# Second attention: half of the add into x moves from VectorE to ScalarE and GpSimd

## The diff under test

For tiles 0 to 5 DVE adds only the second column half of the product to x. ACT scales the first half by the gate into one of two new buffers, one step later, and GpSimd adds that buffer to x behind its low part of the values. For tiles 6 and 7 DVE adds both halves, the second one first. The wait of DVE on its own denominator sum goes by a semaphore shared by several stages.

```diff
+        DIRECT = B - 2
+        leading = [c.sb(f"leading{i}", [P, D]) for i in range(2)]
+        led = c.sem("e_led")
...
                 pool.tensor_tensor(value_low(j), raw_values[j][:], f32(value_high(j)), ALU.subtract).then_inc(v_lo, 1)
+                t = b - 2
+                if 0 <= t < DIRECT:
+                    pool.wait_ge(led, t + 1)
+                    pool.wait_ge(x_part, t + 1)
+                    pool.tensor_tensor(g.x[:, t, :], g.x[:, t, :], leading[t % 2][:], ALU.add).then_inc(x_done, 1)
...
                     act.copy(value_high(j), raw_values[j][:]).then_inc(v_hi, 1)
+                    t = b - 3
+                    if 0 <= t < DIRECT:
+                        act.wait_ge(x_part, t + 1)
+                        act.activation(leading[t % 2][:], output(t % 2)[:, 0:D], ACT.Copy,
+                                       scale=g.gates[:, 1:2]).then_inc(led, 1)
...
+            step_done = Chain(dve, g.dve_steps)
+
             def normalise(b, i):
 
                 dve.wait_ge(exp_done, b * 2 + 2)
-                dve.tensor_reduce(paired(den), shifted(i % 2), AX.X, ALU.add).then_inc(den_done, 1)
-                dve.wait_ge(den_done, b + 1)
+                step_done(dve.tensor_reduce(paired(den), shifted(i % 2), AX.X, ALU.add))
...
                 if old:
 
+                    t = b - 2
                     dve.wait_ge(pv_done, b)
-                    rows = g.x[:, b - 2, :]
-                    dve.scalar_tensor_tensor(out=rows, in0=output(i)[:, 0:D], scalar=g.gates[:, 1:2], in1=rows,
+                    rows = g.x[:, t, :]
+                    dve.scalar_tensor_tensor(out=rows, in0=output(i)[:, D:2 * D], scalar=g.gates[:, 1:2], in1=rows,
                                              op0=ALU.mult, op1=ALU.add).then_inc(x_part, 1)
-                    dve.wait_ge(x_part, b - 1)
-                    dve.scalar_tensor_tensor(out=rows, in0=output(i)[:, D:2 * D], scalar=g.gates[:, 1:2], in1=rows,
-                                             op0=ALU.mult, op1=ALU.add).then_inc(x_done, 1)
+                    if t >= DIRECT:
+                        dve.wait_ge(x_part, t + 1)
+                        dve.scalar_tensor_tensor(out=rows, in0=output(i)[:, 0:D], scalar=g.gates[:, 1:2], in1=rows,
+                                                 op0=ALU.mult, op1=ALU.add).then_inc(x_done, 1)
```

More of the change, by code:

```diff
@@ L1275, in attention1 @@
         v_hi, v_lo = c.sem("e_vhi"), c.sem("e_vlo")
+        DIRECT = B - 2
+        leading = [c.sb(f"leading{i}", [P, D]) for i in range(2)]
+        led = c.sem("e_led")
         scores_done, max_done, sub_done, exp_done = (c.sem("e_" + n) for n in ("scores", "max", "sub", "exp"))
-        den_done, rden_done, norm_done = c.sem("e_den"), c.sem("e_rden"), c.sem("e_norm")
+        rden_done, norm_done = c.sem("e_rden"), c.sem("e_norm")
         turned, hi_done, lo_done = c.sem("e_turned"), c.sem("e_hi"), c.sem("e_lo")
```

## What the kernel has to compute

```python
x = x + jnp.tanh(g_xattn[1]) * _L1_xattn_ref(_layernorm(x, axis=-1), ctx_768, Wq, Wk, Wv, Wo, bo)
# _L1_xattn_ref: 16 heads of 64, 77 keys for each of 8 batches
sim = jnp.einsum('bhid,bhjd->bhij', q, k) * SCALE
attn = jax.nn.softmax(sim, axis=-1)
out = jnp.einsum('bhij,bhjd->bhid', attn, v)
out = out.transpose(0, 2, 1, 3).reshape(B, Nq, INNER_DIM)
return out @ Wo + bo
x = x + jnp.tanh(g_ffn[1]) * _L1_ffn_ref(_layernorm(x, axis=-1), ...)
```

## The kernel as it stood

| | |
|---|---|
| median of 3 runs | 565.59 us (562.44 to 567.62) |
| profiled execution, its own time | 565.44 us |
| its span in the trace | 563.7 us |
| busy PE / DVE / ACT / POOL | 488.6 / 405.4 / 322.2 / 252.2 us |
| mean granted TensorE clock | 0.929 |
| 368 to 380 us: busy PE / DVE / ACT / POOL of 12 us | 9.62 / 10.86 / 8.09 / 9.20 us |

### Its profile

The page is one execution under the profiler, slowest core; times in us unless marked ns, Lnnn a source line. Parts: engine busy times, 40 slices in busy tenths (PEclk is TensorE's granted clock), DMA queues, the critical chain, the costliest instruction groups (busy, mean ns, idle before and its releaser), DMA issues. The chain is left out here.

```text
span 563.7 us, 9519 instructions
## 1 busy us (share of the span) xinstructions
PE 488.6 (87%) x2970; PEld 432.4 (77%) x2970; DVE 405.4 (72%) x799; ACT 322.2 (57%) x690; POOL 252.2 (45%) x218
## 2 busy tenths in 40 slices
PE   3989999999999879679997954888567999999996
PEld 3968999999999769568885623777545888888885
DVE  3687878778888587648894353899649778787776
ACT  2466666666666434557762643667436656566652
POOL 2005555555555324635552740887422253355410
PEclk9998999999999965969997986899869999999999
DMA  8003000000000040125522784333000433322101
GB/s 258 29 1 95 2 1 3 1 0 0 0 0 0 5 146 28 49 78 166 172 73 65 222 236 148 91 91 90 1 1 1 134 93 95 93 93 75 50 8 37
DMA packets 48774, 38.45 MB, mean 68 GB/s; under 512 B 4069, under 2 KB 41509, under 8 KB 48741
## 3 DMA queue, kind: packets, MB, share of 16 engines
q1 hardware_dynamic: 42157, 33.06, 19.4%
q10 hardware_dynamic: 5560, 2.89, 2.0%
q0 software_dynamic: 1024, 2.10, 1.2%
HBM read 28.76 MB, written 9.27 MB: 67 GB/s over the span
## 5 line engine op out<-in xcount | busy, mean ns | idle before, releaser
L406 POOL TENSOR_TENSOR sb_weights<-sb_weights,sb_rden 128x616 f32<-128x616 f32 x64 | 77.7, 1214 | 67.1 <-DVE sb_rden L507 67.1
L1719 DVE TENSOR_TENSOR sb_fhidden<-sb_fsilu,ps_all 128x512 f32<-128x512 f32 x64 | 43.8, 685 | 31.4 <-ACT sb_fsilu L1649 28.6
L1527 POOL TENSOR_TENSOR sb_fws_lo<-sb_expert_w,sb_fws_hi 128x512 fp32r<-128x512 f32 x22 | 33.8, 1538 | 65.9 <-ACT sb_fws_hi L1524 65.1
L494 DVE TENSOR_REDUCE sb_neg_max<-ps_all 128x1 f32<-128x616 f32 x64 | 51.1, 799 | 12.2 <-PE ps_all L80 11.6
L1649 ACT ACTIVATE sb_fsilu<-ps_all 128x512 f32<-128x512 f32 x64 | 38.1, 597 | 34.1 <-PE ps_all L80 33.2
L482 ACT ACTIVATE sb_weights<-ps_all,sb_neg_max 128x616 f32<-128x616 f32 x64 | 50.5, 788 | 6.0 <-DVE sb_neg_max L494 5.9
L78 PE MATMUL ps_all<-sb_xn2T_hi,sb_fws_hi 128*128 128x512 f32 x128 | 51.1, 399 | 2.6 <-DVE sb_fhidden L1719 2.6
L1706 DVE TENSOR_TENSOR sb_fhid_lo<-sb_fhidden,sb_fhid_hi 128x512 fp32r<-128x512 f32 x64 | 52.7, 824 | 0.8 <-ACT sb_fhid_hi L1637 0.7
L79 PE MATMUL ps_all<-sb_xn2T_lo,sb_fws_hi 128*128 128x512 f32 x128 | 50.2, 392 | 0.0
L80 PE MATMUL ps_all<-sb_xn2T_hi,sb_fws_lo 128*128 128x512 f32 x128 | 50.1, 392 | 0.0
L1637 ACT CAST sb_fhid_hi<-sb_fhidden 128x512 fp32r<-128x512 f32 x64 | 39.5, 617 | 14.4 <-DVE sb_fhidden L1719 14.3
(11 more groups left out here) (294 smaller groups left out, 1588.4 us busy)
## 6 DMA issues: line engine op xcount, KB each, us to landing
sb_expert_w<-in_L_ffn_W_dram SPq DMA_DIRECT2D x24, 256.0 KB, 3.4
values<-sb_vstage SPq DMA_DIRECT2D x16, 308.0 KB
sb_vraw<-values SPq DMA_DIRECT2D x8, 576.0 KB, 4.2
sb_spread<-mix SPq DMA_DIRECT2D x8, 512.0 KB, 4.2
sb_expert_w<-in_L_ffn_w_gate_dram SPq DMA_DIRECT2D x8, 256.0 KB, 4.3
sb_expert_w<-in_L_ffn_w_up_dram SPq DMA_DIRECT2D x8, 256.0 KB, 4.5
sb_expert_w<-in_L_ffn_w_down_dram SPq DMA_DIRECT2D x8, 256.0 KB, 5.1
expert_in<-sb_zeros SPq DMA_DIRECT2D x8, 160.0 KB, 8.8
```

Source lines behind the costliest of these rows:

```text
L406: pool.tensor_tensor(w, w, rden[:, u % 4:u % 4 + 1].to_broadcast([P, KEYS]), ALU.mult).then_inc(norm_done, 1)
L494: dve.tensor_reduce(neg_max[:, s % 2:s % 2 + 1], scores(s), AX.XY, ALU.max, negate=True).then_inc(max_done, 1)
L1719: dve.tensor_tensor(hidden[u % 2][:], silu[u % 2][:], up_bank(u, 1), ALU.mult).then_inc(mult_done, 1)
```

## Measured

About level: a run takes 0.43% more time than it did.

| | before | changed |
|---|---|---|
| median of 18 runs each | 565.6 us | 568.03 us |
| lowest to highest | 562.44 to 568.57 | 565.97 to 571.04 |
| ratio, 95% interval | | 1.0043 [1.0023, 1.0063] |
| span of the profiled execution | 563.7 us | 567.7 us |
| busy DVE / ACT / POOL | 405.4 / 322.2 / 252.2 us | 402.9 / 323.3 / 254.7 us |

The kernel became 2.4 us slower, 0.43% (by the interval 1.3 to 3.6 us). DVE has 2.5 us less to do, GpSimd 2.5 us more.

What follows compares the result with a forecast made beforehand. The prediction took the loop to be bound by DVE and ACT waiting on each other in turn (0 us gained), and the drain to pay: 565.6 + 2.3 + 0.3 (clock) = 568.2 us, 8 in 10 between 564.2 and 571.6.

Steps and rivals of the forecast that it cites:

- The loop gains nothing, since DVE waits there for ACT's exponentials: Second attention's loop: removing one DVE add only lengthens its wait from 0.47 to about 0.86 us; period unchanged, 0 us.
- ACT and GpSimd have room for the new work: Loop: ACT's scaling, about 0.35 us, fits in 1.97 us idle; GpSimd's add, 0.46 us, in a gap of about 1.4.
- In the drain the statistics wait for GpSimd's add of tile 5, and that puts the last low parts off by 2.3 us: Drain: tile 5 is finished at 402.3 us, so DVE's statistics and the last tile's low parts come later, +2.3 us.
- TensorE's clock, falling in a longer idle stretch ahead of the last product, adds 0.3 us, up to 1: Drain, last product: TensorE idles longer before it; if its clock falls, up to 1 us more, entered as +0.3 us.
- The sum: Whole kernel: 565.6 + 2.3 + 0.3 = 568.2 us; chance of staying within 1% 0.82.
- The strongest way to the other side, a loop that follows DVE's work: Loop: each of six steps shortens by 0.39 us and the drain's wait is hidden, 563.2 us; no separate chance given.

## Review

### Why the prediction was right

Behind the loop come two drain steps that finish the last two tiles. TensorE can multiply a tile only when DVE has computed the low part of its weights (what is left of the fp32 numbers beside their high part). The main cause of the 2.4 us: in the first drain step DVE waits 4.17 us for GpSimd to finish the add into x of tile 5, and the low parts of the last tile, queued behind that wait on DVE, come 2.2 us later. A kernel in which nothing but such a wait was added to the one before took 1.0034 times its time [1.0013, 1.0055], against 1.0043 [1.0023, 1.0063] for the change. With the change kept, but GpSimd's add placed ahead of its own 2.9 us operation (the low part of the values), the ratio is 1.0 [0.9974, 1.0026].

- *The loop gains nothing, since DVE waits there for ACT's exponentials.* Right. The wait before the denominator sum grew from 0.47 to 0.85 us in each of six steps, 2.3 us in all, and the period stayed at 6.55 us. The room for DVE's work was measured from the other side too: one or two more operations of 0.26 us on DVE in each step left the period at 6.55 us, four brought it to 7.02 us and the time up by 0.39% [0.07, 0.70].
- *ACT and GpSimd have room for the new work.* Right, though ACT's part is a little dearer than forecast: it takes 0.42 us on ACT (0.35 was expected) and 0.46 us on GpSimd in each step. ACT still idles 1.70 us ahead of the exponentials (1.97 before), GpSimd 1.0 us ahead of its scaling of the weights (1.4 before). With the same work on both and the add placed earlier, nothing was lost.
- *In the drain the statistics wait for GpSimd's add of tile 5, and that puts the last low parts off by 2.3 us.* Right: 2.20 us by the two traces (they start 8.38 us behind the last reciprocal, before 6.18 us).
- *TensorE's clock, falling in a longer idle stretch ahead of the last product, adds 0.3 us, up to 1.* No row stood behind either figure, and both are too small for the profiled execution. There the product of the last tile ran wholly at 1.2 GHz, where the kernel before had it at 2.4 GHz, and the piece from those low parts to the last statistics took 6.49 us, not 4.48: +2.0 us. Behind it the span is another 1.0 us longer, for which no cause was isolated. An earlier start of the loop hid 1.2 us of that. The way there was also not quite the one forecast: the idle stretch did grow, from 0.89 to 2.11 us, but the clock had already fallen in the product of tile 6, ahead of it, and did not come back. The same happens in the product of tile 6 in the kernel before (granted 0.50 from 399 to 401 us), but there the clock is back at 1.00 from 402 us on. With the wait alone it was back too (1.00 from 401 to 404 us), and the last product, behind 2.73 us of idling, still began at the lower level. With the add moved forward the product of the last tile, behind 1.81 us of idling, ran mostly at the lower level as well, so a low clock in the drain is not the change's doing alone.
- *The sum.* From the last reciprocal to the end the profiled execution is 5.2 us longer than before (2.2 + 2.0 + 1.0); the timed difference is 2.4 us, close to the wait alone. So the executions do not all pay for the clock on top of what the kernel before pays. How much of the 2.4 us is the later start of the low parts and how much the clock stays open. The mean clock of a whole execution was 0.919 in 18 runs of the changed kernel (0.907 to 0.926) and 0.925 in 35 of the one before (0.912 to 0.933): a little lower with the change, but not said where. That 568.2 us came within 0.2 us of the median is partly luck, since the difference is known only as 1.3 to 3.6 us and the term for the clock was a guess.
- *The two levels.* Of the clock the Trainium skill, on its page "TensorE: Matmul & The Clock Gate" (Part 1: The HAM clock gate), says that the gate has a half and a full rate and that the number of slow matmuls at the start of a kernel differs from run to run of one kernel. The traces here agree on the two rates: in the products of the last two tiles a matmul of 128x256 takes 0.33 to 0.36 us or 0.52 to 0.55 us, save where the level changes. No kernel was traced twice, so the second point is not shown here for single matmuls.
- *The strongest way to the other side, a loop that follows DVE's work.* It would have given 563.2 us. It fell with the unchanged period, and with the time unchanged (ratio 1.0) when moving GpSimd's add forward cut the drain's wait from 4.17 to 1.31 us.

### What to carry to other kernels

An engine that is busy 10.9 of 12 us need not set the period. Here DVE and ACT waited for each other in turn, and DVE's one short wait in a step (0.47 us) grew by all that was taken off DVE. So look for such a wait first: where an engine still waits for another in each step, less work on it is no gain by itself. When the last writer of a buffer moves to another engine, follow its semaphore into the drain, where the reader may stand ahead of critical work in its own queue. Where the moved piece sits in the new engine's order (ahead of or behind a 2.9 us operation) decided here over the whole result (+2.4 us or none).

### What the hardware showed unexpectedly

Multiply-adds of 128x128 on DVE that do not depend on each other start 0.26 us apart, though each is recorded with 0.34 us; the two adds into x, the second of which waits for the first, start 0.38 us apart. Such an operation is priced by the distance of starts. GpSimd's and DVE's operations did not get slower with the moved work: the add on GpSimd took 462 ns beside 459 ns for a like one before, its low part 2930 ns beside 2923 ns, and DVE's denominator sum 1.11 us in the step where GpSimd's add runs beside it (394.05 and 394.06 us), 1.12 us before.
